# Holding the row gathers of a graph-attention kernel to three batches ahead of the query products

**Profile.** One profiled execution on the slowest core, in us unless ns is written; L12 is line 12 of the kernel. 1 busy time (PEld: TensorE's weight loads), 2 busy tenths in 40 slices (PEclk: granted clock), 3 DMA queues, 4 the chain that ended last, 5 costly groups with the idle time before them and its releaser, 6 DMA issues.

```text
span 1364.4 us, 30042 instructions
## 1 busy us (share of the span) xinstructions
PE 1059.4 (78%) x6847; PEld 868.9 (64%) x6848; DVE 994.3 (73%) x2879; ACT 801.1 (59%) x2256; POOL 892.7 (65%) x930
## 2 busy tenths in 40 slices
PE   6999999678777676777767677777777877665997
PEld 3545544577667665767667666676667766554987
DVE  6797748687777776767767676776767677775986
ACT  3777767676656565666555566654556555552446
POOL 3566717767777777777777777777777777773000
PEclk9999989888888788888777898877888788897999
DMA  6989785334434444444344344334444434434132
GB/s 192 367 321 368 292 317 161 106 108 117 119 109 116 118 117 119 114 118 115 110 118 117 116 116 118 116 109 120 118 114 117 118 109 116 117 110 116 38 113 82
DMA packets 109636, 194.52 MB, mean 143 GB/s; under 512 B 23353, under 2 KB 75412, under 8 KB 103196
## 3 DMA queue, kind: packets, MB, share of 16 engines
q0 software_dynamic: 41680, 113.71, 29.3%
q1 hardware_dynamic: 65868, 78.84, 16.5%
q10 hardware_dynamic: 1920, 0.36, 0.2%
HBM read 134.15 MB, written 59.48 MB: 142 GB/s over the span
## 4 chain that ended last, share of the span: by engine, by line
POOL 34%; PE 23%; issue 20%; DVE 14%; DVEq 4%; ACT 2%; DMA 2%; POOLq 1%; ACTq 0%; SPq 0%
POOL kv L1344 34%; PE pb L1716 6%; DVE agg L787 3%; PE pb L1787 3%; PE pb L1737 3%; DVEq L758 3%; PE pb L1883 2%; PE pb L1829 2%; PE pb L1981 2%; DMA kv<-table,idx_now 2%; PE pb L1957 1%; PE pb L1818 1%; DVE kv L488 1%; DVE work L738 1%; ACT work L1473 1%
## 5 line engine op out<-in xcount | busy, mean ns | idle before, releaser
L1344 POOL DMA_INDIRECT kv<-table,idx_now x832 | 791.7, 952 | 291.2 <-issue 249.3
L787 DVE TENSOR_TENSOR agg<-agg,pb 128x136 f32 x832 | 241.5, 290 | 200.0 <-issue 69.8
L1883 PE MATMUL pb<-work,onehot 128*128 128x136 f32 x1664 | 321.2, 324 | 73.0 <-DVE agg L787 44.5
L1883 PEld LDWEIGHTS pb<-work,onehot 128*128 128x128 f32 x1664 | 266.1, 224 | 93.5 <-issue 74.0
L1829 PE MATMUL pb<-q_all,work 128*128 x1664 | 264.9, 311 | 0.7 <-ACT work L1486 0.4
L1486 ACT ACTIVATE work<-pb 128x512 f32<-128x512 f32 x208 | 123.5, 594 | 236.4 <-PE pb L1818 235.5
L1473 ACT ACTIVATE work<-lane,neg_lane 128x128 f32<-128x128 f32 x800 | 252.9, 389 | 0.0
L1829 PEld LDWEIGHTS pb<-q_all,work 128*128 128x128 f32 x1664 | 241.8, 223 | 7.1 <-issue 5.7
L1818 PE MATMUL pb<-ident,onehot 128*128 128x128 f32 x832 | 155.4, 317 | 58.1 <-ACT onehot L1480 53.0
L630 DVE TENSOR_TENSOR work<-kv,pb 128x512 f32<-128x512 f32 x208 | 142.2, 684 | 74.7 <-DMA kv<-table,idx_now 50.5
L1818 PEld LDWEIGHTS pb<-ident,onehot 128*128 128x128 f32 x832 | 108.9, 161 | 82.2 <-ACT onehot L1480 74.5
(11 more groups left out here) (221 smaller groups left out, 1238.5 us busy)
## 6 DMA issues: line engine op xcount, KB each, us to landing
table<-kv SPq DMA_DIRECT2D x49, 1024.0 KB, 5.6
kv<-table,idx_now POOLq DMA_INDIRECT x832, 2.7
seg<-item_bias SPq DMA_DIRECT2D x52, 64.0 KB
kv<-base_rows SPq DMA_DIRECT2D x7, 448.0 KB, 4.8
kv<-in_x_dram SPq DMA_DIRECT2D x8, 384.0 KB, 5.6
pair<-in_x_dram SPq DMA_DIRECT2D x24, 128.0 KB
base_rows<-pair SPq DMA_DIRECT2D x24, 128.0 KB
onehot<-in_x_dram SPq DMA_DIRECT2D x7, 384.0 KB
```

The costliest lines, as they stand in the source:

```text
L787: v.tensor_tensor(a, a, PB[banks[i // 2 % len(banks)]][:, (i % 2) * 256:(i % 2) * 256 + W], ALU.add).then_inc(s_added, 1)
L1344: pool.indirect_dma_start(out=kv[:, o:o + 2 * D], out_offset=None, in_=table, in_offset=bass.IndirectOffsetOnAxis(ap=idx_now[par][:, i:i + ...
L1883: mm = t_.matmul(PB[banks[k % len(banks)]][:, u * 256:u * 256 + W], onehot[:, o:o + P], wv[:, b % WR, h * 2 + u, :], start=True, stop=True)
```

**Old kernel.**

- median of three runs: 1364.33 us
- the profiled execution: time, span: 1366.14 us, 1364.4 us
- busy: PE, DVE, ACT, POOL: 1059.4, 994.3, 801.1, 892.7 us
- gathers (L1344): count, busy, first and last start: 832, 791.7 us, 197.0 and 1244.8 us
- granted TensorE clock, mean: 0.865 of full speed

**Task.**

```python
k = _decomp(node_feat, node_type, w_comp_k, w_basis_k).reshape(n, H, DK)
q = _decomp(node_feat, node_type, w_comp_q, w_basis_q).reshape(n, H, DK)
v = _decomp(node_feat, node_type, w_comp_v, w_basis_v).reshape(n, H, DK)
kt = jnp.einsum('nhi,thij->tnhj', k, relation_att)[edge_type, src]
e = (q[dst] * kt).sum(-1) * relation_pri[edge_type] * scale
m = jax.ops.segment_max(e, dst, num_segments=n)
ex = jnp.exp(e - m[dst])
denom = jax.ops.segment_sum(ex, dst, num_segments=n)
a = ex / denom[dst]
vt = jnp.einsum('nhi,thij->tnhj', v, relation_msg)[edge_type, src]
agg = jax.ops.segment_sum(a[..., None] * vt, dst, num_segments=n)
out = _decomp(agg.reshape(n, DH), node_type, w_comp_a, w_basis_a)
out = jax.nn.relu(out + node_feat @ loop_weight + bias)
# and then: _layernorm(x + out)
```

**Change tried.** From group 4 on (the fifth group) each batch of gathers gets a second wait: `s_edge_queries` must have reached the count that stands for the query products of the batch three places back. The loop over groups starts two groups later, and groups 2 and 3 are written out in front of it without that wait.

```diff
+        LEAD = 3
...
                     after(pool, s_weighted, g - 2, NBATCH, b + 1)
                     hold_apart(pool)
+                    if not known(g):
+
+                        pool.wait_ge(s_edge_queries, g * NBATCH + b + 1 - LEAD)
+                        hold_apart(pool)
                     for u in range(4):
                         i = b * 4 + u
                         o = (par * G + i) * 2 * D
...
             gather(0, 0, 0)
             gather(1, 1, 0)
-            with pool.Fori(1, GROUPS // 2) as it:
+            gather(2, 0, 1)
+            gather(3, 1, 1)
+            with pool.Fori(2, GROUPS // 2) as it:
                 gather(it * 2, 0, it)
                 gather(it * 2 + 1, 1, it)
```

**Predicted.** The prediction took POOL's gathers, 1.26 us apart, to set the pace of the edge stage. One stall of 2.1 us carried to the end gave 1364.3 + 2.1 = 1366.4 us, with a range of 1361 to 1373 us.

**Effect.** Run time stayed within half a per cent, up by 0.18%.

The changed kernel takes 1366.38 us (median of 19 runs, 1364.25 to 1368.48), the kernel before 1364.26 us beside it (19 runs, 1360.16 to 1366.2). The ratio is 1.0018, with a 95% interval of 1.0011 to 1.0025: slower by 2.1 us by the medians and by 2.5 us by the ratio, which is small and clear of noise. The profiled execution of the changed kernel has a span of 1365.0 us against 1364.4 us before. One reason to be careful is a pause that every kernel has, before and after, ahead of the first gather of group 2, which has no new wait: in the eight traces it is between 1.4 and 5.0 us longer than the usual gap.

The account below looks back on a forecast made before the run.

Parts of the forecast that it names:

- That POOL's delay is carried to the end one to one: Edge stage: whatever POOL loses anywhere is lost at the end; DVE already waits for gathered rows 38 times, 50.5 us.
- Where it stalls: Group 4, first held: gathers of batch 6 wait for PE's query products of batch 3, latest behind the chain of maxima.
- The size of the stall: Group 4: products end at 393.86 us, gathers of batch 6 start at 391.81, so they move by about 2.1 us.
- That the instructions hide: POOL's gathers: the 176 added waits and semaphore steps should hide under the 0.95 us of the gather before.
- The strongest way to the other side: POOL's added waits and arithmetic do not hide: 0.05 us or more per 176 batches, about 9 us, 1375 us; slower 0.24.
- That later groups have slack: Group 13: products end at 747.69, gathers start at 753.54, 5.9 us of slack, so the wait is met before asked.
- One stall or many: Edge stage: one stall of 2.1 us in group 4; from then on POOL runs 2.1 us later and PE catches up.

**Why the prediction was right.**

**What it costs and why.** The change makes the kernel about 2.1 us slower (1366.38 us against 1364.26; ratio 1.0018, interval 1.0011 to 1.0025). The main cause is that POOL, which paces the edge stage with one gather each 1.25 us and hardly a pause, is held in one place: at batches 5 and 6 of group 4, the first group with the new wait, for 2.9 us in the trace. With the wait in group 4 alone the kernel was as slow (ratio 1.0024, interval 1.0015 to 1.0033, a single stall of 3.15 us); with the wait in all later groups and not in group 4 the difference from before was within the noise (1.0002, 0.9993 to 1.0011).

**That POOL's delay is carried to the end one to one.** The prediction argued this from DVE's waits for gathered rows (50.5 us over 38 times before), and it held. Stalls of 2.9, 3.15 and 8.5 us in three kernels (the change, the wait in group 4 alone, the same wait set two batches back) cost 2.5, 3.3 and 8.3 us by their ratios, within their intervals. Nothing is won back: from the first gather of group 5 to the last gather of the stage these three take 842.0, 842.0 and 842.3 us, and three kernels that were not held in group 4 (the one before, the one with the wait in later groups only, the one with the wait eight batches back) take 843.0, 841.9 and 842.5 us. The spread of about 1 us among the latter, from single gathers that last up to 1.38 us in place of 0.95, is why the last gather is only 1.3 us later than in the one trace before. The delay does not show at once: the first key product of group 5 starts at 412 us in both traces, that of group 7 at 488.90 before and 491.08 after. Rows that DVE does not yet need can come late for nothing, but in this kernel the reserve runs out anyway: DVE first waits for rows at 488.90 us before, in group 7, and at 441.11 us after, in group 5.

**Where it stalls.** The prediction took batch 6 of group 4, the first group with the wait, since PE's products come latest behind the chain of maxima, at batch 3. The stall is there, and in no later group. Another came at batch 5, which the rows before had free by 2.0 us (products of batch 2 ended at 384.78, gathers at 386.80). In the trace after, those products ran at a granted clock of 0.50 in place of 1.00 and took 1.92 us in place of 1.05, and POOL was 0.6 us earlier there. With the wait in group 4 alone the clock at that place was 1.00 and batch 5 was not held. The total does not depend on it, because batch 6 is held until the products of batch 3 have ended in either case. Those took 1.92 us before and 1.91 us with the wait in group 4 alone, at a clock of 0.50, so part of what batch 6 waits for is the lower clock behind the chain; how much of the loss a full clock there would save was not measured.

**The size of the stall.** It was put at 2.1 us, from the end of the products of batch 3 (393.86) to the start of the gathers of batch 6 (391.81). That term was too small: a held gather does not start when the products end but about 0.8 us later (here 386.70 to 387.49 and 393.34 to 394.13, and the same in the kernels held more). So 2.05 + 0.8 = 2.9 us for that batch. The trace after comes to the same: without stalls batch 6 would have started at 391.19, its products ended 2.15 us after that, and 2.15 + 0.79 = 2.94 us is the sum of the stalls at batches 5 and 6. That the predicted 1366.4 us met the median is thus partly luck: the cost is 2.1 us by the medians and 2.5 us by the ratio, and the trace has 2.9.

**That the instructions hide.** The strongest way to the other side was that the 176 added waits and their arithmetic take 0.05 us or more each, about 9 us on top of the stall, which gave 1375 us. With all of them in place but set eight batches back, where they never bind, the ratio is 0.9999 (0.999 to 1.0008). The gap before a gather that has the added wait but is not held stays at 0.30 us.

**That later groups have slack.** It was read from one group, 5.9 us in group 13. The even groups have less, 4.2 us in group 14 (gathers of batch 6 at 793.84, products of batch 3 ended at 789.62), and groups 5 and 6 have least, 1.5 us (400.35 and 401.82) and 1.8 us. That is still enough, since it is more than the 0.8 us from the end of the products to a held start. The same shortcut failed when the wait was drawn one batch tighter. From the row of group 13 that kernel was expected to lose 6.7 us, all in group 4; it lost 22.9, and 14.7 us of stalls came in every second later group, where the products end 0.8 us too late and not 0.8 us early.

**One stall or many.** Early, POOL is ahead of its readers (DVE waits for no rows before 488.90 us in the kernel before), so one stall gives POOL's lead away and the next batches find the wait met. Later, DVE waits for POOL's rows, and PE's products move with them: with the wait two batches back in all groups POOL comes to group 14 16.5 us later than before, and the products of batch 3 end 16.4 us later (805.99 against 789.62). So the distance between gathers and products is about the same after a stall as before it, and a wait that is too tight binds again. That PE moves because it waits for DVE is the likely link; the steps between were not followed one by one. With the wait two batches back but not in group 4, the even groups from 6 to 22 are held all the same, and the kernel is 1.5% slower (1383.13 us); with that tighter wait in group 4 alone there are 8.5 us of stalls there and none later (1370.36 us). Why it is the even groups whose products come later stays open.

**Why one wait stops everything behind it.** In the traces a held gather moves every gather behind it; POOL starts no later one in between. The Trainium skill ("DMA: Bandwidth & Descriptors", "Anatomy of one DMA — SWDGE (gpsimd) path") says that a wait for a semaphore is served by the sequencer that issues the transfer, before it is sent off, and not by the DMA engines. The traces agree: the time of the wait, 1.59 and 1.94 us, stands as idle time of POOL ahead of the held gather, and nothing of it is won back on the way.

**What to carry to other kernels.**

In this kernel an engine that works without a gap ahead of its readers sets the pace even where nobody waits for it yet, and the pause that a new wait gave it was paid in full once the reserve was gone. Price such a wait batch by batch from two timelines, the waiting engine's starts against the signalling engine's ends, over a whole period of the loop and for early and late groups both, and add the time from signal to start. Look at the granted clock beside the signalling engine's rows too: a product that took 1.05 us in one execution took 1.92 us in another. Here a wait that bound while the signalling engine ran by itself cost once, and one that bound where that engine followed the waiting one cost again and again.

**What the runs showed of the hardware.**

- From the end of the eight matmuls to the start of the gather that waited for them it takes 0.78 to 0.80 us in all 29 stalls of the five traces that have any (386.70 to 387.49; 393.34 to 394.13; 805.99 to 806.77). The ends of matmuls are modelled in this profile, so it is a distance between two records and not the pure time of the signal; for pricing such a wait in this kernel it is the number to add.
- A second wait on a changing value, with the register arithmetic for it, costs POOL nothing that can be measured between two indirect DMAs of 0.95 us with 0.30 us between them: with 176 of them that never bind the ratio is 0.9999 (0.999 to 1.0008).
- The same eight matmuls of a batch of query products took 1.05 us where the granted clock was 1.00 and 1.92 us where it was 0.50 (383.16 with the wait in group 4 alone, 384.78 with the full change).
- The line of the source view "PE pb L1837: 22.4, 64" overstates the loss more than seven times: 2.9 us are stalls, the rest is the standing gap of 0.30 us, which is put down to whichever signal came last.
